# Two of four token blocks of a quantized down product computed in the layout of the output

**Trace summary.** One profiled execution on the slowest core, in us unless ns is written; L12 is line 12 of the kernel. 1 busy time (PEld: TensorE's weight loads), 2 busy tenths in 40 slices (PEclk: granted clock), 3 DMA queues, 4 the chain that ended last, 5 costly groups with the idle time before them and its releaser, 6 DMA issues.

```text
span 240.5 us, 3882 instructions
## 1 busy us (share of the span) xinstructions
PE 230.2 (96%) x1455; PEld 188.7 (78%) x1455; DVE 149.8 (62%) x325; ACT 121.9 (51%) x222; POOL 70.9 (29%) x97
## 2 busy tenths in 40 slices
PE   7987999999999999999999999999999899998994
PEld 7977899988997899989999899889999544433342
DVE  0744322887466557855886546546555597999963
ACT  2567603666324444345344434445435669944932
POOL 8340910444000000480663400000000065663850
PEclk9999968999999999999999999999999999999999
DMA  5990019000000000000000000000000000000044
GB/s 182 301 337 13 0 34 329 24 0 3 0 0 0 3 0 0 3 0 3 3 0 0 3 0 0 3 1 0 3 0 3 1 0 0 3 0 0 0 172 177
DMA packets 7105, 9.61 MB, mean 40 GB/s; under 512 B 800, under 2 KB 4912, under 8 KB 7088
## 3 DMA queue, kind: packets, MB, share of 16 engines
q1 hardware_dynamic: 6624, 9.11, 11.0%
q10 hardware_dynamic: 144, 0.26, 0.4%
q0 software_dynamic: 320, 0.01, 0.1%
HBM read 7.28 MB, written 2.10 MB: 39 GB/s over the span
## 4 chain that ended last, share of the span: by engine, by line
PE 81%; DVE 10%; issue 4%; ACT 2%; POOL 2%; POOLq 0%; DVEq 0%
PE ps L1017 54%; PE ps L1164 6%; DVE hmax L860 4%; PE ps L1347 3%; PE ps L1064 3%; PE ps L1001 2%; PE ps L1299 2%; DVE hid L855 2%; PE ps L1047 1%; PE ps L1204 1%; PE ps L1373 1%; PE ps L1009 1%; PE ps L1103 1%; POOL hid L980 1%; DVE hi L902 1%
## 5 line engine op out<-in xcount | busy, mean ns | idle before, releaser
L1017 PE MATMUL ps<-vh,pth 128*128 128x256 f32 x128 | 37.3, 292 | 0.3 <-DVE ptl L605 0.3
L1017 PE MATMUL ps<-vl,pth 128*128 128x256 f32 x128 | 36.1, 282 | 0.0
L1017 PE MATMUL ps<-vh,ptl 128*128 128x256 f32 x128 | 36.1, 282 | 0.0
L480 ACT ACTIVATE prob<-ps,small 128x1024 f32<-128x1024 f32 x16 | 17.8, 1115 | 21.7 <-DVE small L750 21.7
L495 ACT ACTIVATE outT<-ps,small 128x128 f32<-128x128 f32 x32 | 10.0, 366 | 33.7 <-PE ps L1204 33.7
L1017 PE MATMUL ps<-x1h,xh 128*128 128x512 f32 x64 | 26.2, 409 | 0.0
L748 DVE TENSOR_REDUCE small<-ps 128x1 f32<-128x1024 f32 x16 | 19.6, 1222 | 10.1 <-PE ps L1017 9.9
L1017 PE MATMUL ps<-x1h,xl 128*128 128x512 f32 x64 | 25.2, 393 | 0.0
L1017 PEld LDWEIGHTS ps<-vh,pth 128*128 128x128 f32 x128 | 24.4, 191 | 0.9 <-issue 0.9
L1017 PE MATMUL ps<-x1l,xh 128*128 128x512 f32 x64 | 25.0, 390 | 0.0
L1017 PEld LDWEIGHTS ps<-vl,pth 128*128 128x128 f32 x128 | 24.5, 191 | 0.0
(11 more groups left out here) (226 smaller groups left out, 557.2 us busy)
## 6 DMA issues: line engine op xcount, KB each, us to landing
result<-yst SPq DMA_DIRECT2D x8, 256.0 KB, 2.1
xn<-in_x SPq DMA_DIRECT2D x4, 256.0 KB, 5.9
xn<-in_x SPq DMA_DIRECT2D x2, 512.0 KB, 9.2
wdn<-in_L_ffn_w_down SPq DMA_DIRECT2D x1, 704.0 KB, 7.4
wgn<-in_L_ffn_w_gate SPq DMA_DIRECT2D x1, 640.0 KB, 4.4
wun<-in_L_ffn_w_up SPq DMA_DIRECT2D x1, 640.0 KB, 5.3
a<-in_L_ffn_aux_weight SPq DMA_DIRECT2D x2, 256.0 KB, 6.2
wvf<-in_L_cond_Wv SPq DMA_DIRECT2D x1, 512.0 KB, 10.8
```

Of the source, the lines that this page charges most:

```text
L480: act.activation(prob[:, j % 2, :], ps[:, 2 * (j % 2):2 * (j % 2) + 2, :], ACT.Exp, bias=col("nb", j % 2), scale=ATT_SCALE, accum_out=col( ...
L1017: last = pe.matmul(dst, a, b, start=(n == 0), stop=(n == len(passes) - 1))
```

**Old kernel.**

| | us |
|---|---|
| median of 3 runs | 240.14 |
| lowest and highest run | 239.92, 242.85 |
| the profiled execution | 242.43 |
| its span, first to last instruction | 240.5 |
| granted TensorE clock, mean over the span | 0.984 of full speed |

**Computes.**

```python
def _act_fake_quant(x, clip_factor):
    scale = jax.nn.sigmoid(clip_factor) * jnp.max(jnp.abs(x)) / QMAX
    return jnp.clip(_ste_round(x / scale), -QMAX - 1.0, QMAX) * scale
...
h = _act_fake_quant(jax.nn.silu(gate) * up, clip_down[0])          # (2, 1024, 704)
return jnp.einsum('bsi,hi->bsh', h, _weight_fake_quant(w_down))    # (2, 1024, 256)
...
x = x + _L0_ffn_ref(...)        # the residual, x1 in the kernel
x = x + _L1_ffn_ref(...)
```

**Change tried.** For blocks 2 and 3 (`ROWS = 2` and up) the operands of the down product change places: 128 rounded tokens are held still and the 256 columns of `downT` move past them. The result has tokens on partitions, the layout of the output, and takes 24 matmuls a block of 256 columns each. `rows_back` and `rows_out` of these blocks are gone. What they need instead is made while the second maximum is being found: PE transposes the residual of both blocks (16 squares) and the column of weight scales (2 squares), ACT copies them to `yst` and to `wbc` (the memory of `on_s`), and 10 of the 20 products that keep PE busy are left out; those that stay go to bank 7. After the product DVE multiplies by `hs` and by `wbc` in one instruction and writes into `x1T` (`scaled`), and the residual is added to it in a further instruction, on POOL for three half blocks and on DVE for the last.

Two widenings, (1, 4) and (2, 4), go from POOL to ACT. ACT copies the rows of block 0 ahead of its pieces of block 3, and those of block 1 after them. SP waits for the additions of blocks 2 and 3.

```diff
               (1, 0, "dve", "pool"), (1, 1, "act", "act"), (1, 2, "dve", "pool"), (1, 3, "dve", "pool"),
-              (1, 4, "act", "pool"), (1, IF, "dve", "pool"),
+              (1, 4, "act", "act"), (1, IF, "dve", "pool"),
-              (2, 4, "act", "pool"),
+              (2, 4, "act", "act"),
+    ROWS = 2
+    def add_on(n, oc):
+        return "dve" if (n, oc) == (NH - 1, DC - 1) else "pool"
+    def added_upto(n, oc):
+        return sum(add_on(i, j) == add_on(n, oc) for i in range(ROWS, n + 1) for j in range(DC) if (i, j) <= (n, oc))
...
-        AMAX_BANK, HMAX_BANK = 1, 5
+        AMAX_BANK, HMAX_BANK, WSC_BANK, WARM_BANK = 1, 5, 6, 7
+        wbc = on_s
...
             for n in range(NH):
                 b, q0 = n // 2, 2 * (n % 2)
                 for oc in range(DC):
-                    if n * DC + oc + 1 < NH * DC:
+                    if n < ROWS:
                         sp.wait_ge(y_ready, n * DC + oc + 1)
                     else:
-                        sp.wait_ge(last_y_ready, 1)
+                        sp.wait_ge(added[add_on(n, oc)], added_upto(n, oc))
                     sp.dma_start(out[b].rearrange("(c p q) f -> c p (q f)", p=P, q=NQ)[oc][:, q0 * D:(q0 + 2) * D],
                                  yst[:, n, oc, :]).then_inc(stored, 16)
...
                     copy(yst[:, n, oc, :], ps[:, 4 + 2 * (n % 2) + oc, :], y_ready)
+            for m in range((NH - ROWS) * DC):
+                act.wait_ge(x1b_ps, m + 1)
+                copy(yst[:, ROWS + m // DC, m % DC, :], ps[:, (0, 1, 4)[m % 3], :], x1n_ready)
+            act.wait_ge(wbc_ps, 1)
+            for k in range(2):
+                copy(wbc[:, k, :], ps[:, WSC_BANK, 0:D], wbc_ready)
             act.wait_ge(ih_ready, 1)
             for q in pieces:
+                if q[:2] == (NH - 1, 0):
+                    rows_out(0)
                 if q[2] == "act":
                     act.activation(piece_of(hi8, hir, q), piece_of(hid, hidr, q), ACT.Copy,
                                    scale=col("ih")).then_inc(rounded["act"], 1)
                 if q[3] == "act":
                     act.wait_ge(rounded[q[2]], rounded_upto(q, q[2]))
                     copy(piece_of(hq, hqr, q), piece_of(hi8, hir, q), hq_ready["act"])
-            for n in range(NH - 1):
-                rows_out(n)
-            rows_out(NH - 1, [0])
+            rows_out(1)
...
                     dve.scalar_tensor_tensor(out=t, in0=ps[:, 2 * (n % 2) + c, :], scalar=col("dsc", c), in1=t,
                                              op0=ALU.mult, op1=ALU.add).then_inc(yT_ready, 1)
+            def scaled(n):
+                for oc in range(DC):
+                    dve.wait_ge(rows_ps, (n - ROWS) * DC + oc + 1)
+                    dve.scalar_tensor_tensor(out=x1T[:, n, oc, :].rearrange("p (k d) -> p k d", k=2),
+                                             in0=ps[:, 2 * (n % 2) + oc, :].rearrange("p (k d) -> p k d", k=2),
+                                             scalar=col("hs"), in1=wbc[:], op0=ALU.mult,
+                                             op1=ALU.mult).then_inc(scaled_ready, 1)
+                for oc in range(DC):
+                    if add_on(n, oc) == "dve":
+                        dve.wait_ge(scaled_ready, (n - ROWS) * DC + oc + 1)
+                        dve.tensor_tensor(yst[:, n, oc, :], x1T[:, n, oc, :], yst[:, n, oc, :],
+                                          ALU.add).then_inc(added["dve"], 1)
+            dve.wait_ge(wbc_ready, 2)
+            dve.wait_ge(x1n_ready, (NH - ROWS) * DC)
             for n in range(NH):
                 for q in pieces:
                     if q[0] == n and q[2] == "dve":
...
                 if n == 0:
                     link(dve.tensor_scalar(col("dsc", 0, 2), wsc[:, 12:14], col("hs"), None, ALU.mult))
                 if n >= 1:
-                    down_out(n - 1)
-            down_out(NH - 1)
-            dve.wait_ge(y_ps, NH * DC)
-            dve.tensor_copy(yst[:, NH - 1, DC - 1, :], ps[:, 4 + 2 * ((NH - 1) % 2) + DC - 1, :]).then_inc(last_y_ready, 1)
+                    (down_out if n - 1 < ROWS else scaled)(n - 1)
+            scaled(NH - 1)
         @block.gpsimd
...
             pool.wait_ge(ih_ready, 1)
+            pool.wait_ge(x1n_ready, (NH - ROWS) * DC)
             for q in pieces:
                 if q[3] == "pool":
                     pool.wait_ge(rounded[q[2]], rounded_upto(q, q[2]))
                     pool.tensor_copy(piece_of(hq, hqr, q), piece_of(hi8, hir, q)).then_inc(hq_ready["pool"], 1)
+            for n in range(ROWS, NH):
+                for oc in range(DC):
+                    if add_on(n, oc) == "pool":
+                        pool.wait_ge(scaled_ready, (n - ROWS) * DC + oc + 1)
+                        pool.tensor_tensor(yst[:, n, oc, :], x1T[:, n, oc, :], yst[:, n, oc, :],
+                                           ALU.add).then_inc(added["pool"], 1)
...
-            pe.wait_ge(sil_ready, NU)
-            keep_warm(4, 20)
+            pe.wait_ge(sil_ready, NU + 1)
+            for m in range((NH - ROWS) * DC):
+                n, oc = ROWS + m // DC, m % DC
+                if m >= 3:
+                    pe.wait_ge(x1n_ready, m - 2)
+                for k in range(2):
+                    for c in range(DC):
+                        s = k * D + oc * P
+                        last = pe.transpose(ps[:, (0, 1, 4)[m % 3], k * D + c * P:k * D + (c + 1) * P],
+                                            x1T[:, n, c, s:s + P], ident[:])
+                last.then_inc(x1b_ps, 1)
+            pe.wait_ge(upc_ready, len(POOL_UNITS))
+            for c in range(DC):
+                last = pe.transpose(ps[:, WSC_BANK, c * P:(c + 1) * P],
+                                    wsc[:, 12 + c:13 + c].broadcast_to([P, P]), ident[:])
+            last.then_inc(wbc_ps, 1)
+            keep_warm(WARM_BANK, 10)
             pe.wait_ge(hm_ready, NU + 1)
             spread_max(col("hm"), HMAX_BANK).then_inc(hmT_ps, 1)
-            keep_warm(4, 8)
+            keep_warm(WARM_BANK, 8)
             def down(n):
                 b = n // 2
                 if n == 0:
+                    pe.wait_ge(x1n_ready, (NH - ROWS) * DC)
                     pe.wait_ge(*up_read(NU - 1))
                 def product(i, c):
...
                     if q:
                         pe.wait_ge(hq_ready[q[0][3]], widened_upto(q[0], q[0][3]))
+                def rows(i, oc):
+                    for k in range(2):
+                        at = k * D + oc * P
+                        dst = ps[:, 2 * (n % 2) + oc, k * D:(k + 1) * D]
+                        if i < IF:
+                            t = n * HALF + at
+                            pe.matmul(dst, hq[:, i, t:t + P], downT[:, i, :], start=(i == 0 and k == 0), stop=False)
+                        else:
+                            side, t = slice(b * IREST, (b + 1) * IREST), n % 2 * HALF + at
+                            last = pe.matmul(dst, hqr[side, t:t + P], downT[side, IF, :], start=False, stop=(k == 1))
+                    if i == IF:
+                        last.then_inc(rows_ps, 1)
                 for i in range(IC):
                     piece_ready(i)
                     for c in range(DC):
                         if i == 0 and n >= 2:
                             pe.wait_ge(yT_ready, (n - 2) * DC + c + 1)
-                        product(i, c)
+                        (product if n < ROWS else rows)(i, c)
             def rows_back(n):
                 pe.wait_ge(yT_ready, DC * (n + 1))
+                if n == 1:
+                    pe.wait_ge(wbc_ready, 2)
                 for oc in range(DC):
-                    if n >= 2:
-                        pe.wait_ge(y_ready, (n - 2) * DC + oc + 1)
                     for k in range(2):
                         for c in range(DC):
                             s = k * D + oc * P
...
             down(2)
             rows_back(1)
             down(3)
-            rows_back(2)
-            rows_back(3)
```

More of the change, by code:

```diff
@@ L302, in build_block @@
         hm_ready, hmT_ps, ih_ready = sem("hm_ready"), sem("hmT_ps"), sem("ih_ready")
-        last_y_ready = sem("last_y_ready")
+        x1b_ps, x1n_ready, wbc_ps, wbc_ready = sem("x1b_ps"), sem("x1n_ready"), sem("wbc_ps"), sem("wbc_ready")
+        rows_ps, scaled_ready = sem("rows_ps"), sem("scaled_ready")
+        added = {e: sem(f"added_{e}") for e in ("dve", "pool")}
         rounded = {e: sem(f"rounded_{e}") for e in ("dve", "act")}
```

**Effect.** Run time went down by 0.53%.

| | kernel before | changed kernel |
|---|---|---|
| median of 20 runs | 239.87 us (238.73 to 242.85) | 238.98 us (237.87 to 241.63) |
| profiled execution, span | 240.5 us | 237.5 us |
| from ACT's first rounding to the end of the span | 240.475 - 219.409 = 21.07 us | 237.495 - 217.187 = 20.31 us |

The ratio of the times is 0.9947, with a 95% interval of 0.9921 to 0.9972: the changed kernel is faster, by 0.9 us between the medians and by 1.3 by the ratio. The ratio leaves out the few executions that lie over 1.5 per cent above the fastest of their kernel. The profile prints a span to 0.1 us only, so the last row of the table takes both times from the trace itself; the stage is 0.76 us shorter.

A forecast was written before the change was run, and what follows sets the result against it. PE's pace bounds the stage to 234.6, then the way back to rows and a queue of stores. Terms 0 + 0.2 + 0 + 0.7 give 0.9 us off 240.14: 239.2 us, range 238.6 to 240.3.

The forecast's parts named there:

- Before the maximum: PE before the second maximum: 2.2 us of products removed, 2.1 us of transposes added; cost nothing, without margins up to 0.2 us.
- The widenings: Block 1's down products: two widenings moved from POOL to ACT start the half chunk at 226.51 instead of 226.73; gain 0.2 us.
- The products: Down products of blocks 2 and 3: 24 matmuls of 256 columns cost what 12 of 512 did; zero, at most 0.36 us.
- The end: After down(3): shorter way back and emptier store queue, 0.7 us more; last byte at 238.7 to 238.8 instead of 239.62.
- The loads: Rival, down products of blocks 2 and 3: 12 more weight loads a block show, at worst 2.3 us, 241.5 us; chance 0.07.
- The clock: Rival: granted clock halves while the maximum is found, slowing down(0) and half of down(1); 2.6 to 3.4 us more; chance 0.06.
- POOL had 1.04 us to spare: Rival: POOL's three additions become the bound; third forecast 0.4 us early, late from 1.49 us each; chance 0.05.
- two per cent: Whole kernel: 4.8 us taken as what a measurement can tell; within it 0.97, such a gain 0.01, such a loss 0.02.

**Where the prediction was right, and the step that failed.**

**The time.** 239.2 was forecast, 238.98 measured, inside 238.6 to 240.3. The gain was put at 0.9 us; the stage shows 0.76 and the medians 0.89. That the medians come nearer to 0.9 than the stage does is luck as far as the runs show: they also hold the early stretch, which the change leaves alone. Of the 0.76 us, 0.08 are there when the first scaling starts (0.2 forecast) and 0.68 come behind it (0.7 forecast).

**Before the maximum: right.** Zero forecast, zero measured (ACT's first rounding comes 6.12 us after PE's first instruction behind the last up product, in both).

**The widenings: right, a quarter too large.** 0.2 forecast; 0.15 alone and 0.14 undone. The last two chunks took PE 0.97 us instead of the 0.90 I had allowed.

**The products: nearly right.** Zero forecast between 0 and 0.36; each block's 20 + 4 took 2.82 us to the transposes behind them (225.82 to 228.64) against 2.79 before, so 0.03 each. A matmul of 256 columns starts 0.114 us after the last, where the line between 0.056 and 0.225 gave 0.112. The Trainium skill's "Back-to-back issue gap" in "TensorE: Matmul & The Clock Gate" has 81 and 131 ns for 128 and 512 columns in a sustained stream; the trace agrees with neither, and the loss worked out from them did not come.

**The end: right in mechanism.** The first store was forecast at 236.45 and came at 236.62, because PE was 0.12 us later than I had it (the two terms above) and the scaling, POOL's sum and the hand-overs took 0.05 more; the last byte was forecast at 238.7 to 238.8 and came at 238.84. DVE's addition took 1.20 us beside POOL's and not the 1.36 I allowed. In the forecast the second store ended the tail, by 0.09 us; in the run it would have ended by itself at 234.95 + 0.85 + 0.69 = 236.49, ahead of the queue's 236.62. Block 2's second store was issued at 234.31 on the clock of before, not 234.7. That the tail of before is a queue led by block 2 is shown by the run with block 3 alone, which gained nothing from it.

**The rivals.** The loads did not show. The clock stayed at 1.00 up to the end of the products; the run with neither products nor extra transposes shows that this rival's place and its 6.8 us were real and that its price would have been 1.7 us, where I gave 2.6 for a fall at 218.5; for 2.0 of the 6.8 us, until 220.78, PE had nothing to do. POOL had 1.04 us to spare, not 0.4: its two additions of block 2 began at 231.80 on the clock of before instead of 232.12, as soon as its last widening ended, and the scaling of block 3 that its third addition waits for came later than I had it.

**The step that failed: what a measurement can tell.** The prediction says that two per cent, 4.8 us, is about what a measurement of this kernel can tell from no change, and on this it put 0.97 on no change and 0.01 on a gain that can be told. No row stands behind the two per cent; the only spread it had was that of three runs, 2.9 us apart. Twenty runs on each side gave an interval half a per cent wide, 0.9921 to 0.9972, and the whole of it lies below one. So a measurement told a gain of 0.9 us (0.4%), and with a mechanism for it the forecast had to be a faster kernel, not no change. The path and the terms held; what failed is the size of the uncertainty.

The spread of single runs is not the uncertainty of a median, and not noise about one value. In the profiles without the added transposes near 31 us it goes with the early stretch at half clock: with none, 3.4 or 6.8 us of it ACT's first rounding came at 215.9 to 216.1, 217.0 to 217.2 or 219.3 to 219.4. Over all runs this does not settle it. Five executions of the changed kernel have spans of 237.1 to 237.4 us at a mean granted clock of 0.986 or 0.987, and three have 239.5 to 239.8 at 0.985, so the time at half clock alone does not set the span. The ratio's 1.3 us may also hold how the runs of each kernel fell in this spread; where its remaining half microsecond beyond the stage's 0.76 comes from is not shown.

My starting point, the median of three, was 0.27 us above the median of twenty; this is why the forecast time is 0.2 high although the gain between the medians came out as forecast.

**What to carry to other kernels.**

When the end of a kernel is a row of stores, find the first store from which the transfers run without a hole: only what moves that one, or takes blocks out from behind it, moves the end. Where moving it opens a hole, as with both additions on DVE, the store behind the hole sets the end. Here the layout of the last block was worth nothing until the block before it was out of the queue. And compare stages from a common event in the two traces: the spans differed by 3.0 us, the stage by 0.76. And say what a measurement can tell from the number of runs that it will have, not from the spread of a few.

**What the runs showed of the hardware.**

The granted clock stayed at 1.00 while PE ran nothing but transposes of 128 columns for 7.6 us, short waits between them included, and in another run fell to half after PE had waited 2.94 us and done one transpose. A DVE sum of two tiles in SBUF took 0.69 us by itself, 1.20 when it began 0.61 us into a POOL sum of two tiles, ending 0.55 after it, and 0.95 beside the second of two POOL sums of half the size. In the early stretch of matmuls of one and two columns the profiles show the clock at half for no time, 3.4 or 6.8 us with the same code there, and with 24 more transposes near it one of two profiles still shows 6.8 us.
